# Attention and mixture-of-experts block: maxima subtracted on GpSimd, both norms on VectorE, all probability copies on ScalarE

## The chip, the cores and the metric

The kernel runs on one core of one Trainium2 chip. The metric is the device time of one execution in microseconds (us). The engines are TensorE (PE, with its weight loads as PEld), VectorE (DVE), ScalarE (ACT), GpSimd (POOL) and SyncE (SP), which issues most transfers. Each takes its instructions in the order of its own queue; between engines they are ordered by semaphores alone.

## The reference

128 sequences of 128 tokens with 256 values each go through cross attention with 16 heads of 16 values, a relative position bias and a residual, and then through a shared feed-forward layer and 16 experts, each of which takes its 16 best tokens of every sequence.

```python
def _L0_xattn_ref(query, key, value, Wq, bq, Wk, bk, Wv, bv, rel_emb):
    q = (query @ Wq + bq).reshape(B, Lq, H, dk).transpose(0, 2, 1, 3)
    k = (key @ Wk + bk).reshape(B, Lk, H, dk).transpose(0, 2, 1, 3)
    v = (value @ Wv + bv).reshape(B, Lk, H, dk).transpose(0, 2, 1, 3)
    scores = jnp.einsum('bhqd,bhkd->bhqk', q, k) / jnp.sqrt(jnp.float32(dk))
    scores = scores + rel_emb[:, rel_idx][None]
    attn = jax.nn.softmax(scores, axis=-1)
    out = jnp.einsum('bhqk,bhkd->bhqd', attn, v)
    return out.transpose(0, 2, 1, 3).reshape(B, Lq, H * dk)
...
x = x + _L0_xattn_ref(_layernorm(x), ctx, ctx, Wq, bq, Wk, bk, Wv, bv, rel_emb)
x = x + _L0_ffn_ref(_layernorm(x), gate_w, Wg, Wu, Wd, Ws_g, Ws_u, Ws_d)
```

## The kernel before

The program has two phases. `attention_phase` does the attention of one sequence ("batch" b below) after another and stores its residual rows, normed rows and router logits; `ffn_phase` reads them back for the shared layer and the experts. The change is in the first alone.

All 128 batches are written out. `batches(body)` calls each engine's own `body(b, s)` for b from -7 to 130, s = b mod 8. A body holds steps of several batches, so that the engines work on different stages at the same time: inputs are loaded seven batches ahead, the first norm is done three ahead, scores one ahead, probabilities at b, values weighted at b - 1, normed rows transposed at b - 2. The order of the calls in a body is the order of that engine's queue. No planner is involved.

The 16 heads are four groups of four. One batch goes through these steps:

- `stats_in` (VectorE, L729 and L733) takes mean and variance of the input rows, `first_roots` (GpSimd, L309 and L311) the inverse root for two batches at once, `norm_in` (GpSimd, L326) writes the normed rows `xn`. `transposes` (TensorE, L396) and `front_T` (ScalarE, L595) turn them, `project_q` (L405) and `queries` (VectorE, L738) make the queries.
- `ctx_hi` and `ctx_lo` (GpSimd, L334 and L338) split the context of two batches into a rounded part and a remainder. `project_k` (L419) multiplies half of the key columns for two batches; `keys` (VectorE, L749) evicts them from `k_ps` with two instructions, one for even and one for odd heads, the other heads' rows being set to zero by `parity`. `project_v` (L476) and `values` (ScalarE, L600) make the values.
- `scores` (TensorE, L441) fills one PSUM bank for each group, with tiles of 32 rows. `add_bias_and_max` (VectorE, L768) adds the negated bias for each head, writes `sc` and the row's extreme `nmax`. `exps` (ScalarE, L622) takes one exponential for each head, with `nmax` as the bias operand.
- `probs_T` (TensorE, L465) transposes a group's probabilities into `ring[0]` (groups 0 and 2) or `ring[1]` (groups 1 and 3). `probs_out` copies them to `pT`: ScalarE for groups 0 and 2 (L628), VectorE for 1 and 3 (L775).
- `weigh_values` (TensorE, L487, tiles of 32 columns), `outputs` (ScalarE, L633), `outputs_back` (L499) and `normalise` (VectorE, L780 and L782) make the attention's rows. `keep_residual` (GpSimd, L318) has added a bias to the input before, `residual` (GpSimd, L345) adds the two into `x1`.
- `stats_out` (VectorE, L720 and L724), `inverse_root` (GpSimd, L302 and L304) and `second_norm` (GpSimd, L353) write `x2`; `rows_T` (TensorE, L430) and `rows` (ScalarE, L616) turn it, `logits` (L513) and `logits_out` follow once in four batches. SyncE stores `x1`, `x2` and `x2T`.

Buffers that tie the queues together: `sc`, `pr`, `pT`, `x1`, `x2` and `xn` have two copies each, the score banks, `ring`, `front` and the bank shared by `k_ps` and `o_ps` one. So the scores of batch b + 1 wait for all maxima of batch b and for its keys, the probabilities of group 1 for the copy of group 3 of the batch before, and so on. `last_batches` on each engine mixes the end of the last batch with the first steps of the second phase.

Of the kernel before, what the change touches and what calls it, by code (L numbers as in the profile page):

```python
# [11 lines left out]
P = 128  # L12
DC = D // P
# [3 lines left out]
VW = 32  # L17
LW = 32
# [55 lines left out]
def attention_phase(nc, sem, sh, x, ctx_in, wq, wk, wv, bq, bk, bv, rel, gate, x1_d, xn_d, xT_d, lg_d, shared_w):  # L74

    with ExitStack() as ctx:
# [15 lines left out]
        bk_par = sb("bk_par", [P, 2, DC])  # L92
# [11 lines left out]
        qk = [sb(f"qk{k}", [P, 2, DC, 3, P]) for k in range(2)]  # L104
# [29 lines left out]
        k_ps = sh.low[:, 1, 0:2 * S].rearrange("p (b t) -> p b t", b=2)  # L134
# [39 lines left out]
        exp_done = [sem(f"exp_done{g}") for g in range(G)]  # L174
        pt_done = [sem(f"pt_done{g}") for g in range(G)]
# [26 lines left out]
        def part_slots(b, s, m, j):  # L202

            return qk[s // 2 % 2][:, :, m, j, :]
# [84 lines left out]
        def gpsimd(pool):  # L289
# [30 lines left out]
            def norm_in(b, s):  # L320
                k = s // 2 % 2
                ready, used = count(pool, pair(b, s) + 1), count(pool, b - 1)
                pool.wait_ge(par0, 4)
                pool.wait_ge(rstd1, ready)
                wait(pool, t_done, used)
                pool.tensor_scalar(xn[s % 2][:, :], xt[s % 8][:, :], mv1[k][:, s % 2, 0:1], rs1[k][:, s % 2, 0:1],  # L326
                                   ALU.subtract, ALU.mult).then_inc(xn_done, 1)

            def ctx_hi(b, s):
                loaded, used = count(pool, 16 * rounds(b, s, 4)), count(pool, b - 6)  # L330
                pool.wait_ge(par0, 4)
# [4 lines left out]
            def ctx_lo(b, s):  # L336
                pool.wait_ge(chi_done, pair(b, s) + 1)
# [9 lines left out]
            def second_norm(b, s):  # L347
                ready, used, stored = count(pool, b + 1), count(pool, b - 1), count(pool, 16 * (rounds(b, s, 2) - 1))
                pool.wait_ge(bv_ld, 16)
                pool.wait_ge(rstd2, ready)  # L350
                wait(pool, x2t_done, used)
                wait(pool, x2_st[s % 2], stored)
                pool.tensor_scalar(x2[s % 2][:, :], x1[s % 2][:, :], mv2[s % 2][:, 0:1], rs2[s % 2][:, 0:1],  # L353
                                   ALU.subtract, ALU.mult).then_inc(x2_done, 1)

            def body(b, s):
                if live(b + 3):
                    norm_in(b + 3, s + 3)
                if s % 2 == 0:
                    if live(b - 1):  # L360
                        residual(b - 1, s - 1)
                    if live(b + 4):
                        first_roots(b + 4, s + 4)
                    if live(b - 1):
                        inverse_root(b - 1, s - 1, stats2, mv2, rs2, eps2, rstd2)
                        second_norm(b - 1, s - 1)
                    if live(b + 6) and not (isinstance(b, int) and b == -6):
                        ctx_hi(b + 6, s + 6)
                else:
                    if live(b + 2):  # L370
                        keep_residual(b + 2, s + 2)
                    if live(b - 1):
                        residual(b - 1, s - 1)
                    if live(b + 3):
                        keep_residual(b + 3, s + 3)
                    if live(b - 1):
                        inverse_root(b - 1, s - 1, stats2, mv2, rs2, eps2, rstd2)
                        second_norm(b - 1, s - 1)
                    if live(b + 5) and not (isinstance(b, int) and b == -5):
                        ctx_lo(b + 5, s + 5)  # L380
# [3 lines left out]
        def tensor(pe, steps):  # L384
# [24 lines left out]
            def project_k(h, s):  # L409
# [8 lines left out]
                for n, (w, x, c) in enumerate(parts):  # L418
                    last = pe.matmul(k_ps, w[:, c, m * P:(m + 1) * P], x[s // 2 % 4][:, c, :, :],  # L419
                                     start=n == 0, stop=n == len(parts) - 1)  # L420
# [12 lines left out]
            def scores(b, s):  # L433
                pe.wait_ge(qT_done, b + 1)
                pe.wait_ge(ke_done, b - s % 2 + 2)
                for c in range(DC):
                    for g in range(G):
                        if c == 0:
                            wait(pe, max_done[g], GH * b)
                        rows = slice(32 * g, 32 * g + 32)  # L440
                        last = pe.matmul(s_ps[g][:, 2 * c:2 * c + 2, :], qk[s // 2 % 2][rows, s % 2, c, 0, :],  # L441
                                         qk[s // 2 % 2][rows, s % 2, c, 1:3, :], start=True, stop=True)
                last.then_inc(s_done, 1)

            def probs_T(b, s, g):
                pe.wait_ge(exp_done[g], GH * (b + 1))
# [70 lines left out]
            def body(b, s):  # L517
                if isinstance(b, int) and b == B - 1:
                    return last_batches()
                if isinstance(b, int) and b >= B:  # L520
                    return
                if live(b + 1):
                    scores(b + 1, s + 1)
                if live(b + 2):
                    transposes(b + 2, s + 2)
                if live(b):
                    probs_T(b, s, 0)
                    probs_T(b, s, 1)
                if live(b - 1):
                    weigh_values(b - 1, s - 1)  # L530
                if live(b + 2):
# [9 lines left out]
                if live(b):  # L541
                    probs_T(b, s, 2)
                if live(b - 2) and below(b, B + 1):
                    rows_T(b - 2, s - 2)
                if live(b):
                    probs_T(b, s, 3)

# [35 lines left out]
        def scalar(act, steps):  # L583
# [40 lines left out]

            def probs_out(b, s, g):
                act.wait_ge(pt_done[g], b + 1)
                wait(act, av_done, b - 1)
                act.activation(pT[s % 2][:, g, :, :], ring[0][:, :, :], ACT.Copy).then_inc(pT_done[g], 1)  # L628
# [18 lines left out]
            def body(b, s):  # L647
# [4 lines left out]
                if live(b):  # L652
                    exps(b, s, 1)
                if live(b + 2):
# [4 lines left out]
                if live(b):  # L659
                    exps(b, s, 2)  # L660
                    probs_out(b, s, 0)
# [972 lines left out]
```

## Time and profile before

The time is 2714.46 us, the median of three runs (2712.94 to 2716.88). The profiled execution itself took 2716.16 us, 2.3 us more than its span.

| | profiled execution |
|---|---|
| its time, its span | 2716.16 us, 2713.9 us |
| TensorE matmuls, busy | 2668.2 us, 98% |
| TensorE weight loads, busy | 2331.5 us, 86% |
| VectorE busy | 1840.1 us, 68% |
| ScalarE busy | 1532.8 us, 56% |
| GpSimd busy | 1472.6 us, 54% |
| TensorE clock granted, mean | 0.995 |

```profile
PE   8999999999999999999999999999999999999998
DVE  8999999999999996675444445555545455555553
ACT  6889888888989896433333333333333333333332
POOL 5777777777777772000000135666666666666664
```

Each digit is the busy share, in tenths, of one fortieth of the span, 68 us. The first fifteen slices are the attention phase. There three engines are busy nearly all the time; after it TensorE alone is. An engine's share over the whole span is therefore a mean over two phases with different limits, and a matmul's end is modelled, so that a busy TensorE need not be one that can't wait.

### The profile page before, as it was taken

How to read it: one execution, taken by the hardware profiler on the slowest of the kernel's cores; microseconds unless marked ns; L12 is line 12 of the kernel's file. 1: busy time of each engine (PE TensorE's matmuls, PEld its weight loads, DVE VectorE, ACT ScalarE, POOL GpSimd, SP SyncE). 2: the span in 40 equal slices, each digit the busy share in tenths (PEclk: the TensorE clock that was granted, in tenths of full speed). 3: DMA queues.
4: the chain of work that ended last, by engine and by line, in shares of the span. 5: the costliest groups of instructions: out<-in, count | busy, mean ns of one | idle time of the engine just before them, and what ended most of it. 6: DMA issues, size and time to landing. Idle time of an engine off the chain costs nothing.

```text
span 2713.9 us, 65653 instructions
## 1 busy us (share of the span) xinstructions
PE 2668.2 (98%) x22036; PEld 2331.5 (86%) x22036; DVE 1840.1 (68%) x6795; ACT 1532.8 (56%) x3853; POOL 1472.6 (54%) x1561
## 2 busy tenths in 40 slices
PE   8999999999999999999999999999999999999998
PEld 7888888888888888888888888888888888888887
DVE  8999999999999996675444445555545455555553
ACT  6889888888989896433333333333333333333332
POOL 5777777777777772000000135666666666666664
PEclk8999999999999999999999999999999999999999
DMA  4222322232223223223222234444444444444433
GB/s 124 82 87 82 91 86 89 82 95 86 83 83 93 88 84 131 98 95 100 100 97 93 93 84 83 83 85 86 82 76 83 85 84 85 82 84 84 86 61 41
DMA packets 197410, 237.27 MB, mean 87 GB/s; under 512 B 20976, under 2 KB 167792, under 8 KB 196976
## 3 DMA queue, kind: packets, MB, share of 16 engines
q1 hardware_dynamic: 146848, 165.35, 19.8%
q0 software_dynamic: 49152, 67.14, 15.6%
q8 instruction: 181, 2.97, 0.5%
q14 instruction: 125, 1.02, 0.1%
q10 hardware_dynamic: 1104, 0.79, 0.1%
HBM read 130.44 MB, written 102.76 MB: 86 GB/s over the span
## 4 chain that ended last, share of the span: by engine, by line
PE 80%; DVE 9%; issue 5%; ACT 2%; POOL 2%; DMA 0%; DVEq 0%; POOLq 0%; ACTq 0%; SPq 0%
PE bank L1135 39%; PE high L1156 20%; PE high L465 4%; DVE sc L768 3%; PE low L405 3%; PE bank L441 2%; PE high L476 2%; PE low L487 2%; PE low L1120 2%; ACT pr L622 2%; PE low L419 2%; DVE qk L749 2%; PE high L499 2%; PE low L396 1%; DVE st L720 1%
## 5 line engine op out<-in xcount | busy, mean ns | idle before, releaser
L622 ACT ACTIVATE pr<-sc,nmax 128x128 f32<-128x128 f32 x2048 | 651.9, 397 | 0.0
L1135 PE MATMUL bank<-xhi,whi 128*128 128x512 f32 x1536 | 605.4, 394 | 0.0
L1135 PE MATMUL bank<-xhi,wlo 128*128 128x512 f32 x1536 | 598.3, 390 | 0.0
L1135 PE MATMUL bank<-xlo,whi 128*128 128x512 f32 x1536 | 597.9, 389 | 0.0
L1079 POOL DMA_INDIRECT out<-yo,idx x256 | 422.7, 1651 | 297.3 <-DVE yo L1434 206.4
L1059 POOL DMA_INDIRECT inp<-normed_rows,idx x256 | 281.1, 1098 | 427.8 <-DVE xlo L1395 315.0
L1245 ACT ACTIVATE nbias<-bank 128x512 f32<-128x512 f32 x384 | 228.8, 596 | 440.2 <-PE bank L1135 440.1
L768 DVE CUSTOM_DVE_ANT_0 sc<-bank,nbias 128x128 f32<-128x128 f32 x2048 | 461.4, 285 | 2.7 <-PE bank L441 1.8
L1416 DVE TENSOR_TENSOR hlo<-nbias,hhi 128x512 fp32r<-128x512 f32 x384 | 265.9, 692 | 270.3 <-ACT hhi L1251 270.3
L1251 ACT ACTIVATE hhi<-nbias 128x512 fp32r<-128x512 f32 x384 | 243.0, 633 | 362.0 <-DVE nbias L1409 361.9
L1156 PE MATMUL high<-whi,hlo 128*128 128x256 f32 x1520 | 430.1, 283 | 0.0
L1156 PE MATMUL high<-wlo,hhi 128*128 128x256 f32 x1520 | 430.1, 283 | 0.0
L1156 PE MATMUL high<-whi,hhi 128*128 128x256 f32 x1520 | 429.8, 283 | 0.0
L1409 DVE TENSOR_TENSOR nbias<-bank,nbias 128x512 f32<-128x512 f32 x384 | 264.7, 689 | 206.3 <-ACT nbias L1245 205.8
L1135 PEld LDWEIGHTS bank<-xhi,wlo 128*128 128x128 f32 x1536 | 288.3, 188 | 61.2
L1135 PEld LDWEIGHTS bank<-xhi,whi 128*128 128x128 f32 x1536 | 288.6, 188 | 58.2 <-issue 1.7
L1135 PEld LDWEIGHTS bank<-xlo,whi 128*128 128x128 f32 x1536 | 288.8, 188 | 56.5
L465 PE MATMUL high<-ident,pr 128*128 128x128 f32 x2048 | 294.5, 277 | 3.0 <-ACT pr L622 1.0
L1156 PEld LDWEIGHTS high<-whi,hhi 128*128 128x128 f32 x1520 | 291.4, 192 | 3.9
L1156 PEld LDWEIGHTS high<-wlo,hhi 128*128 128x128 f32 x1520 | 291.4, 192 | 3.7
L1156 PEld LDWEIGHTS high<-whi,hlo 128*128 128x128 f32 x1520 | 291.4, 192 | 0.0
L465 PEld LDWEIGHTS high<-ident,pr 128*128 128x128 f32 x2048 | 228.5, 141 | 17.2 <-issue 7.8
(122 smaller groups left out, 4449.8 us busy)
## 6 DMA issues: line engine op xcount, KB each, us to landing
xt<-in_x SPq DMA_DIRECT2D x128, 128.0 KB, 2.7
ct<-in_ctx SPq DMA_DIRECT2D x64, 256.0 KB, 2.9
x_rows<-x SPq DMA_DIRECT2D x128, 128.0 KB, 2.9
normed_rows<-x SPq DMA_DIRECT2D x128, 128.0 KB, 1.9
normed_rows_transposed<-x2T SPq DMA_DIRECT2D x128, 128.0 KB, 2.1
inp<-normed_rows_transposed SPq DMA_DIRECT2D x32, 512.0 KB, 5.4
res<-x_rows SPq DMA_DIRECT2D x32, 512.0 KB, 4.8
out<-yo SPq DMA_DIRECT2D x32, 512.0 KB, 3.3
```

The costliest lines, as they stand in the source:

```text
L405: last = pe.matmul(front[:, m, :], wq_s[:, c, m * P:(m + 1) * P], xT[s % 2][:, c, :], start=c == 0, stop=c == DC - 1)
L465: last = pe.transpose(ring[g % 2][:, j, :], pr[s % 2][:, g, j, :], ident[:, :])
L622: act.activation(pr[s % 2][:, g, j, :], sc[s % 2][:, g, j, :], ACT.Exp, bias=nmax[s % 2][:, g, j:j + 1], scale=-1.0).then_inc(exp_done[g], 1)
L768: dve.tensor_tensor_reduce(out=sc[s % 2][:, g, j, :], in0=s_ps[g][:, j, :], in1=nbias[:, g, j, :], scale=1.0, scalar=-LOWEST, op0=ALU.add, ...
L1059: pool.indirect_dma_start(out=inp[q % 2][:, r, :], out_offset=None, in_=xn_rows, in_offset=bass.IndirectOffsetOnAxis(ap=idx_e[es][:, q * R ...
L1079: pool.indirect_dma_start(out=out_rows, in_=yo[q % 2][:, r, :], in_offset=None, out_offset=bass.IndirectOffsetOnAxis(ap=idx_e[es][:, q * R ...
L1135: last = pe.matmul(bank[:, :], w[k][ws][:, c * F + f * P:c * F + (f + 1) * P], x[s][:, c, :], start=m == 0, stop=m == len(parts) - 1)
L1156: last = pe.matmul(acc, h[s][:, f, r * P:(r + 1) * P], w[2][ws][:, f * D:(f + 1) * D], start=m == 0, stop=m == len(parts) - 1)
L1245: act.activation(act_g[f % 2], g_ps[f % 2][:, :], ACT.Gelu).then_inc(gelu_done, 1)
L1251: act.activation(hhi[s][:, f, :], hid[f % 2], ACT.Copy).then_inc(hhi_done, 1)
L1409: dve.tensor_tensor(hid[f % 2], u_ps[f % 2][:, :], act_g[f % 2], ALU.mult).then_inc(hid_done, 1)
L1416: dve.tensor_tensor(hlo[s][:, f, :], hid[f % 2], hhi[s][:, f, :].bitcast(fp32), ALU.subtract).then_inc(hlo_done, 1)
```

## The change

- **Maxima.** For groups 2 and 3 GpSimd subtracts the scores from the rows' extremes, in place and for four heads with one 128x512 instruction (`less_max`), and ScalarE then takes one 128x512 exponential without operands (`exp_of_less`) where it took four. Groups 0 and 1 (`EARLY`) stay as they were. `exps_in` counts the exponentials that are now one or four.
- **Norms.** `norm_in` and `second_norm` go from GpSimd to VectorE; the second one a batch later (b - 2).
- **Probability copies.** All four `probs_out` of a batch are on ScalarE. `last_batches` keeps the two on VectorE.
- **Keys.** The queries and the keys get tiles of their own, `qT` and `kT`, and `keys` is one `scalar_tensor_tensor` over even and odd heads: the PSUM bank is read twice over, the bias added and the result multiplied by `parity`. The scores read `kT` in two pieces of 128 columns instead of one of 256.
- **Orders.** On TensorE transposes stand ahead of scores, weighted values directly behind them, and the probabilities go 1, 0 and 3, 2. On VectorE the maxima go 0, 3, 1 and later 2, with the norms ahead of the first and behind the third, and input statistics are taken six ahead instead of five. ScalarE's and GpSimd's queues are in new orders too; `ctx_lo` moves to the body of `ctx_hi`.

```diff
+            def less_max(b, s, g):
+                pool.wait_ge(max_done[g], GH * (b + 1))
+                top = nmax[s % 2][:, g, :].rearrange("p (j o) -> p j o", o=1).to_broadcast([P, GH, S])
+                pool.tensor_tensor(sc[s % 2][:, g, :, :], top, sc[s % 2][:, g, :, :],
+                                   ALU.subtract).then_inc(less_done[g], 1)
...
             def residual(b, s):
                 pool.wait_ge(att_done, b + 1)
+                wait(pool, x2_done, b - 1)
...
             def body(b, s):
-                if live(b + 3):
-                    norm_in(b + 3, s + 3)
+                if live(b):
+                    less_max(b, s, 2)
+                if live(b + 1):
+                    less_max(b + 1, s + 1, 3)
                 if s % 2 == 0:
-                    if live(b - 1):
-                        residual(b - 1, s - 1)
                     if live(b + 4):
                         first_roots(b + 4, s + 4)
                     if live(b - 1):
+                        residual(b - 1, s - 1)
+                    if live(b + 6) and b > -6:
+                        ctx_hi(b + 6, s + 6)
+                    if live(b - 1):
                         inverse_root(b - 1, s - 1, stats2, mv2, rs2, eps2, rstd2)
-                        second_norm(b - 1, s - 1)
...
+                    if live(b + 6) and b > -6:
+                        ctx_lo(b + 6, s + 6)
                 else:
+                    if live(b - 1):
+                        residual(b - 1, s - 1)
                     if live(b + 2):
                         keep_residual(b + 2, s + 2)
                     if live(b - 1):
-                        residual(b - 1, s - 1)
+                        inverse_root(b - 1, s - 1, stats2, mv2, rs2, eps2, rstd2)
                     if live(b + 3):
                         keep_residual(b + 3, s + 3)
...
+                if live(b + 2):
+                    transposes(b + 2, s + 2)
                 if live(b + 1):
                     scores(b + 1, s + 1)
-                if live(b + 2):
-                    transposes(b + 2, s + 2)
-                if live(b):
-                    probs_T(b, s, 0)
-                    probs_T(b, s, 1)
                 if live(b - 1):
                     weigh_values(b - 1, s - 1)
+                if live(b):
+                    probs_T(b, s, 1)
+                    probs_T(b, s, 0)
...
+            def exp_of_less(b, s, g):
+                act.wait_ge(less_done[g], b + 1)
+                wait(act, pt_done[g], b - 1)
+                act.activation(pr[s % 2][:, g, :, :], sc[s % 2][:, g, :, :], ACT.Exp).then_inc(exp_done[g], 1)
...
                 if live(b):
                     exps(b, s, 1)
+                    exp_of_less(b, s, 3)
                 if live(b + 2):
                     front_T(b + 2, s + 2)
...
-                if live(b):
-                    exps(b, s, 2)
-                    probs_out(b, s, 0)
                 if live(b - 1):
                     outputs(b - 1, s - 1)
                 if live(b):
-                    exps(b, s, 3)
+                    probs_out(b, s, 1)
+                    probs_out(b, s, 0)
+                if live(b + 1):
+                    exps(b + 1, s + 1, 0)
+                if live(b):
+                    exp_of_less(b, s, 2)
...
+            def norm_in(b, s):
+                k = s // 2 % 2
+                dve.wait_ge(rstd1, pair(b, s) + 1)
+                wait(dve, t_done, b - 1)
+                dve.tensor_scalar(xn[s % 2][:, :], xt[s % 8][:, :], mv1[k][:, s % 2, 0:1], rs1[k][:, s % 2, 0:1],
+                                  ALU.subtract, ALU.mult).then_inc(xn_done, 1)
+
+            def second_norm(b, s):
+                dve.wait_ge(rstd2, b + 1)
+                wait(dve, x2t_done, b - 1)
+                wait(dve, x2_st[s % 2], 16 * (rounds(b, s, 2) - 1))
+                dve.tensor_scalar(x2[s % 2][:, :], x1[s % 2][:, :], mv2[s % 2][:, 0:1], rs2[s % 2][:, 0:1],
+                                  ALU.subtract, ALU.mult).then_inc(x2_done, 1)
...
-                for j in range(2):
-                    last = dve.tensor_scalar(part_slots(h, s, m, 1 + j), k_ps, parity[:, j:j + 1],
-                                             bk_par[:, j, m:m + 1], ALU.mult, ALU.add)
-                last.then_inc(ke_done, 1)
+                dve.scalar_tensor_tensor(kT[s // 2 % 2][:, m, :, :, :].rearrange("p j b t -> p j (b t)"),
+                                         k_ps.to_broadcast([P, 2, 2 * S]), bk_s[:, m:m + 1],
+                                         parity[:, :].rearrange("p (j o) -> p j o", o=1).to_broadcast([P, 2, 2 * S]),
+                                         ALU.add, ALU.mult).then_inc(ke_done, 1)
...
+                if live(b + 3):
+                    norm_in(b + 3, s + 3)
                 if live(b + 1):
                     add_bias_and_max(b + 1, s + 1, 0)
+                    add_bias_and_max(b + 1, s + 1, 3)
                     add_bias_and_max(b + 1, s + 1, 1)
-                if live(b):
-                    probs_out(b, s, 1)
-                if live(b + 1):
-                    add_bias_and_max(b + 1, s + 1, 2)
+                if live(b - 2):
+                    second_norm(b - 2, s - 2)
...
                 if live(b - 1):
                     normalise(b - 1, s - 1)
                 if live(b + 1):
-                    add_bias_and_max(b + 1, s + 1, 3)
+                    add_bias_and_max(b + 1, s + 1, 2)
                 if live(b + 3):
                     keys(b + 3, s + 3)
-                if live(b + 5):
-                    stats_in(b + 5, s + 5)
+                if live(b + 6):
+                    stats_in(b + 6, s + 6)
...
-                if live(b):
-                    probs_out(b, s, 3)
                 if live(b - 1):
                     stats_out(b - 1, s - 1)
```

## Rows read from the trace of the kernel before

**Rows 1.** Waits, 100 to 1000 us: waiter, releaser, us in total, times, longest.

```profile
POOL rs L302 <- DVE mv L724: 105.3, 114, 1.8
ACT v L600 <- PE high L476: 87.1, 113, 1.6
...
DVE qk L749 <- PE low L419: 8.8, 28, 0.3
```

**Rows 2.** VectorE's timeline, one batch: start, length, line, operation, tiles [idle before].

```profile
507.25 0.29 DVE L768 CUSTOM_DVE_ANT_0 sc<-bank,nbias 128x128 f32<-128x128 f32 x1
...
508.94 0.69 DVE L775 COPY pT<-high 128x512 f32<-128x512 f32 x1
509.55 0.28 DVE L768 CUSTOM_DVE_ANT_0 sc<-bank,nbias 128x128 f32<-128x128 f32 x1
...
510.39 0.48 DVE L738 SCALAR_TENSOR_TENSOR qk<-low,scale,bq_neg 128x256 f32<-128x256 f32 x1
510.79 0.24 DVE L780 RECIPROCAL rinv<-high 128x16 f32<-128x16 f32 x1
...
512.24 0.99 DVE L749 TENSOR_SCALAR qk<-low,parity,bk_par 128x256 f32<-128x256 f32 x2
513.15 0.42 DVE L729 BATCH_NORM_STATS2 st<-xt 128x6 f32<-128x256 f32 x1
...
515.07 0.29 DVE L768 CUSTOM_DVE_ANT_0 sc<-bank,nbias 128x128 f32<-128x128 f32 x1
```

**Rows 3.** Timeline of TensorE's weight loads, from one batch's scores to the next; logits.

```profile
513.31 0.77 PEld L441 LDWEIGHTS bank<-qk 32*128 32x128 f32 x16 [0.58 <-issue]
514.41 0.20 PEld L396 LDWEIGHTS low<-ident,xn 128*128 128x128 f32 x2 [0.33 <-issue]
...
515.66 0.81 PEld L487 LDWEIGHTS low<-pT,v 128*32 128x32 f32 x32 [0.17 <-issue]
...
520.76 0.74 PEld L441 LDWEIGHTS bank<-qk 32*128 32x128 f32 x16 [0.17 <-issue]
...
526.06 0.38 PEld L513 LDWEIGHTS high<-x2T,gate_s 128*32 128x32 f32 x16 [0.17 <-issue]
```

**Rows 4.** ScalarE's timeline: four exponentials and two copies that follow one another.

```profile
507.12 1.28 ACT L622 ACTIVATE pr<-sc,nmax 128x128 f32<-128x128 f32 x4
508.29 0.59 ACT L628 ACTIVATE pT<-high 128x512 f32<-128x512 f32 x1
508.76 0.59 ACT L633 ACTIVATE oT<-low 128x512 f32<-128x512 f32 x1
```

**Rows 5.** GpSimd's timeline: root, norm, context remainder, residual.

```profile
507.34 0.19 POOL L302 TENSOR_TENSOR rs<-mv,epsc 128x1 f32<-128x1 f32 x1 [1.58 <-DVE mv L724]
...
508.33 1.23 POOL L353 TENSOR_SCALAR x<-x,mv,rs 128x256 f32<-128x256 f32 x1 [0.17 <-POOL rs L304]
509.52 1.29 POOL L338 TENSOR_TENSOR wlo<-ct,whi 128x512 fp32r<-128x512 f32 x1
...
519.11 0.73 POOL L318 TENSOR_TENSOR xb<-xt,bv_all 128x256 f32<-128x256 f32 x1
```

**Rows 6.** Timelines of VectorE and GpSimd at 55, 8 and 1047 us.

```profile
55.35 0.66 DVE L808 CAST whi<-w_raw 128x1024 fp32r<-128x1024 f32 x1
...
55.51 0.54 POOL L302 TENSOR_TENSOR rs<-mv,epsc 128x1 f32<-128x1 f32 x1 [1.56 <-DVE mv L724]
...
8.58 0.59 DVE L801 TENSOR_SCALAR bq_neg<-bq_s 128x2 f32<-128x2 f32 x1 [1.17 <-DMA bk_s<-in_L_xattn_bk]
...
8.54 0.60 POOL L334 CAST whi<-ct 128x512 fp32r<-128x512 f32 x1
9.15 1.23 POOL L326 TENSOR_SCALAR xn<-xt,mv,rs 128x256 f32<-128x256 f32 x1
...
1047.68 1.22 DVE L1395 TENSOR_TENSOR xlo<-inp,xhi 128x1024 fp32r<-128x1024 f32 x1
...
1047.22 1.23 POOL L353 TENSOR_SCALAR x<-x,mv,rs 128x256 f32<-128x256 f32 x1 [0.17 <-POOL rs L304]
```

More of the change, by code:

```diff
@@ L17 @@
 VW = 32
+EARLY = (0, 1)
 LW = 32
@@ L103, in attention_phase @@
         xT = [sb(f"xT{s}", [P, DC, P]) for s in range(2)]
-        qk = [sb(f"qk{k}", [P, 2, DC, 3, P]) for k in range(2)]
+        qT = [sb(f"qT{k}", [P, 2, DC, P]) for k in range(2)]
+        kT = [sb(f"kT{k}", [P, DC, 2, 2, P]) for k in range(2)]
         v1 = [sb(f"v1{s}", [P, H, VW]) for s in range(2)]
@@ L133, in attention_phase @@
         front = sh.low[:, 0, :].rearrange("p (a t) -> p a t", t=P)
[L134 removed]
+        k_ps = sh.low[:, 1, 0:2 * S].rearrange("p (j n) -> p j n", j=1)
         o_ps = sh.low[:, 1, :].rearrange("p (g t) -> p g t", t=P)
@@ L174, in attention_phase @@
         exp_done = [sem(f"exp_done{g}") for g in range(G)]
+        less_done = [sem(f"less_done{g}") for g in range(G)]
         pt_done = [sem(f"pt_done{g}") for g in range(G)]
@@ L200, in pair, with exps_in @@
             return (b - s % 2) // 2
-        def part_slots(b, s, m, j):
-            return qk[s // 2 % 2][:, :, m, j, :]
+        def exps_in(g, b):
+            return GH * b if g in EARLY else b
         def sync(sp, steps):
@@ L318, in keep_residual @@
                 pool.tensor_tensor(xb[s % 4][:, :], xt[s % 8][:, :], bv_all[:, :], ALU.add).then_inc(xb_done, 1)
[L320 to L327, printed above, removed]
+            def less_max(b, s, g):
[3 more added lines that the diff above has]
+                                   ALU.subtract).then_inc(less_done[g], 1)
             def ctx_hi(b, s):
                 loaded, used = count(pool, 16 * rounds(b, s, 4)), count(pool, b - 6)
-                pool.wait_ge(par0, 4)
+                if b == 2:
+                    pool.wait_ge(chi_done, 1)
                 pool.wait_ge(c_ld[s // 2 % 2], loaded)
@@ L440, in scores @@
                         rows = slice(32 * g, 32 * g + 32)
-                        last = pe.matmul(s_ps[g][:, 2 * c:2 * c + 2, :], qk[s // 2 % 2][rows, s % 2, c, 0, :],
-                                         qk[s // 2 % 2][rows, s % 2, c, 1:3, :], start=True, stop=True)
+                        last = pe.matmul(s_ps[g][:, 2 * c:2 * c + 2, :], qT[s // 2 % 2][rows, s % 2, c, :],
+                                         kT[s // 2 % 2][rows, c, :, s % 2, :], start=True, stop=True)
                 last.then_inc(s_done, 1)
             def probs_T(b, s, g):
-                pe.wait_ge(exp_done[g], GH * (b + 1))
+                pe.wait_ge(exp_done[g], exps_in(g, b + 1))
                 if g < 2:
@@ L727, in stats_in @@
                 dve.wait_ge(x_ld[s % 8], 16 * rounds(b, s, 8))
-                wait(dve, xn_done, b - 3)
                 dve.bn_stats(st1[s % 2][:, :], xt[s % 8][:, :]).then_inc(var1, 1)
@@ L761, in add_bias_and_max @@
             def add_bias_and_max(b, s, g):
-                ready, used = count(dve, b + 1), count(dve, GH * (b - 1))
+                ready, used = count(dve, b + 1), count(dve, exps_in(g, b - 1))
                 dve.wait_ge(nbias_done, g + 1)
@@ L787, in stats_out @@
                 dve.wait_ge(x1_done, b + 1)
-                wait(dve, x2_done, b - 1)
                 stats(x1[s % 2], b, s, st2, mv2, var2, stats2)
@@ L801, in constants @@
                 dve.tensor_scalar(bq_neg[:, :], bq_s[:, :], SCALE, None, ALU.mult).then_inc(const_dve, 1)
-                for j in range(2):
-                    last = dve.tensor_scalar(bk_par[:, j, :], bk_s[:, :], parity[:, j:j + 1], None, ALU.mult)
-                last.then_inc(const_dve, 1)
             def shared_weight_parts(k):
```

41 lines of the change are left out of this document (14 added, 27 removed).

## Prediction

> **What bounds the kernel now.** I read the views in this order: the time by slices (table above), which splits the span into the attention phase, up to about 1030 us, and the expert phase behind it, where the diff changes no instruction; then, for the attention phase, the waits, and then one batch of each engine's timeline. In the waits [rows 1], 114 and 113 turns of a once-a-batch wait fit into 900 us: a batch takes 7.89 to 7.96 us, 7.93 below. VectorE waits there for 8.8 us in all, ScalarE 87.1/113 = 0.77 us a batch, GpSimd at least 105.3/114 = 0.92 us a batch, for VectorE. So VectorE holds the pace, although the page gives TensorE 98%. The timeline says the same [rows 2]: from the first maximum of a batch (507.25) to that of the next (515.07) VectorE takes 7.82 us, each instruction starting where the one before lets it. The length that counts is from start to start, as neighbours overlap.
>
> TensorE is close behind. From one batch's scores to the next it needs 7.45 us where it waits for nobody (513.31 to 520.76 in [rows 3]); the router logits, in every fourth batch, add 0.38 us and a gap of 0.17 us on each side (the row shows the one before), 0.72/4 = 0.18 us a batch. That is 7.63. So whatever VectorE is relieved of, the order of TensorE's work as it stands gives back 0.30 us a batch at most.
>
> **VectorE, part by part** (from [rows 2] unless said). Out: two copies of transposed probabilities, 0.61 us each (508.94 to 509.55; the other is the same instruction), and the two key evictions, 512.24 to 513.15, 0.91. In: one key eviction of 512 columns out of PSUM. The queries' instruction of the same kind has 256 columns and takes 0.40; a PSUM copy of 512 takes 0.61. So 0.61 at least, 0.80 at most (twice the queries'); I take 0.64, near the copy. In too: two norms, 256 columns from SBUF to SBUF. VectorE does no such thing in this phase. From below: the cast of 1024 columns, SBUF to SBUF, takes 0.66 [rows 6], a quarter is 0.17; from above: half of the pair of key evictions, 256 columns from PSUM, 0.46. I take 0.25, as the cast has the same memory at both ends. Sum: 7.82 - 1.22 - 0.91 + 0.64 + 0.50 = 6.83 (6.64 to 7.41).
>
> **ScalarE** [rows 4]. Four exponentials of 128 columns take 1.17 (507.12 to 508.29), a copy of 512 columns 0.47 (508.29 to 508.76). Eight exponentials, 2.34, become two of 512 columns: 0.94 if they cost as the copy does, 2.34 if width saves nothing; the copy is the nearest row (same columns, same engine), so 0.94. Two copies come from VectorE, 0.94. Sum -0.46; the other end, +0.94, would just eat the 0.77 it idles.
>
> **GpSimd** [rows 5]. Two norms of 1.23 go. Two subtractions of 128x512 come. Their nearest row is L338, 128x512 with two operands, 1.29; a longer end is 1.29 + 0.50 = 1.79, if the repeated maximum costs what per-partition operands seem to cost the norm (1.23 for 256 columns, against 0.73 for the two-operand L318). At 1.29 the sum is +0.12, which its idle 0.92 covers. But what stood off VectorE's path now stands on it: the exponentials of groups 2 and 3 wait for GpSimd, behind whatever is ahead of these subtractions in its queue. Group 3's exponentials come a whole ScalarE turn later and are covered by that; group 2's maxima come late in VectorE's order, but its exponentials are also put behind three copies and group 0.
>
> **TensorE** [rows 3]. The work is the same. Its pauses stand where the tile shape changes: 0.17 ahead of scores (520.76, where nothing else holds it), 0.33 behind them, 0.17 ahead of the weighted values (515.66). The new order has transposes, scores, weighted values, probabilities: the values follow the scores directly, so that 0.33 and 0.17 become one pause, taken as 0.33. That is 7.63 - 0.17 = 7.46; if it saves nothing, 7.63. Moving the second norm's store and the input loads costs nothing: they have a batch or more of buffer on SP's queue, and the loads run six batches ahead; if that cover were gone, one landing of a few us once would show, not one a batch.
>
> If nothing else came in, TensorE at 7.46 would be the bound, 0.47 a batch under today.
>
> **What does come in: VectorE and GpSimd in each other's way** [rows 6]. At 55.35 VectorE runs a cast from SBUF to SBUF, and GpSimd's one-column add, started at 55.51, takes 0.54 and ends with the cast; the same add takes 0.19 at 507.34 [rows 5]. At 8.58 it is the other way round: a VectorE instruction of two columns lasts 0.59 us and ends 0.03 after a GpSimd cast (8.54, 0.60 long). So an SBUF-to-SBUF instruction of VectorE and one of GpSimd seem not to run together. Against it stands 1047.68: a VectorE subtraction of two SBUF operands, begun 0.46 into a GpSimd norm, and neither is longer than elsewhere; but that is another kind of instruction. The two norms are the kind of the first two cases. The Trainium skill ("SBUF — State Buffer", Who interferes with whom) has this as a rule: a VectorE copy, cast or tensor_scalar in a two-port mode and a GpSimd instruction share a port pair, and the one that issues second is fully blocked until the first is done. By that rule the change would take the course worked out next; of the rows the first two agree, and the third, which the page's rule for two SBUF inputs would also forbid, does not.
>
> **The forecast: a ring through both engines.** The first norm follows the second statistics directly and gets ahead of GpSimd's root: it delays that by 0.35 (0.54 - 0.19). The second norm stands behind the maxima of groups 0, 3 and 1. Ready 0.25 + 12 x 0.21 = 2.78 us after the statistics (0.21: eight maxima from 507.25 to 508.94), it meets GpSimd, which has by then gone through: delay 0.35, root 0.99 (507.34 to 508.33), then in turn a context remainder 1.29 or a residual 0.73, mean 1.01, and the subtraction of group 2, 1.29: it ends 3.64 after the statistics, plus a hand-over between the engines, taken as 0.08, half of the 0.17 that the norm at 508.33 waits for GpSimd's own root. The norm waits 0.9. Behind it follow on VectorE: norm 0.25, queries 0.40, normalisation 0.61 (510.79 to 512.24 less four maxima), group 2's maxima 0.84, keys 0.64, both statistics 1.31 (513.15 to 515.07 less a copy): 4.05. Ring: 4.05 + 3.64 + 0.08 = 7.77 a batch, over TensorE's 7.46. Against 7.93 that is 0.16 less; over some 120 batches (128 less the first few, which wait for weights) -19 us. The profiled execution took 2716.2 us around a span of 2713.9, so 2697; it lies 1.7 above the median shown, so 2695. With the short ends (norm 0.17, keys 0.61, no delay of the root) the ring is 7.31 and TensorE binds: 2658. With long ones (norm 0.46, keys 0.80, subtraction 1.4) it is 8.25 and the kernel 38 us slower: 2753. I take the middle since the prices lie near the low rows.
>
> **Rivals.** (1) The norms do not wait: VectorE's own ports suffice, as at 1047.68. Then TensorE binds: 0.47 x 120 = 56 us less, 2658. For it: that row, and the slack in the other sums. Against it: the two-column instruction of 0.59 us.
> (2) GpSimd's next subtraction gets in ahead of the waiting norm. Group 3's maxima are done long before group 2's subtraction ends, so the next subtraction is already queued; if it takes the port, the ring grows by 1.29 to 9.06, and the kernel is 1.13 x 120 = 136 us slower, 2850; in every second batch, 8.41, 2772. It decides as soon as GpSimd has two released instructions in a row when the norm is ready. Against it: at 8.58 the VectorE instruction got in although GpSimd went on with its norm at 9.15.
> (3) The subtraction takes 1.79 because of the repeated operand: the ring is 8.27, 2755.
> That a norm gets no faster mode and thus shares nothing belongs to (1): at 0.46 VectorE needs 7.25 and TensorE still binds.
>
> **How the numbers follow.** Forecast 0.45, (1) 0.32, (2) 0.18, (3) 0.05. The range goes from under (1), 2650, to (2) in every second batch, 2775; what is left out is most of (2) and little else. A measurement here tells 0.2%, 5.4 us, from no change. Faster by more: (1) and about 0.32 of the forecast's 0.45 = 0.64; within: 0.06; slower: 0.07 of the forecast, (2) and (3) = 0.30. The forecast's own range is 2658 to 2753.
>
> **What would show it.** Right: the second norm on VectorE lasts about 1 us where a free one lasts 0.3, and GpSimd's add of one column lasts over 0.4 in most batches; TensorE's waits before scores grow; the idle of GpSimd ahead of the root shrinks. Rival 1: both norms under 0.35 us, and VectorE waits for TensorE every batch. Rival 2: second norms over 2 us. The sums are wrong if the subtraction is not near 1.29, the 512-column exponential not near 0.6, or the pause between scores and weighted values not 0.33. The forecast as a whole falls if the batch is under 7.5 or over 8.1 us.

## Result and profile after

The kernel after takes **2647.6 us** (median; 2646.6 to 2648.8) against 2715.2 for the kernel before, timed beside it: a ratio of 0.975 (95% interval 0.9735 to 0.9769). That is 67 us less, where 20 were forecast, and 2.4 us below the low end of the range. The profiled execution has a span of 2644.7 us at a mean granted clock of 0.997, which is the upper level (2.4 GHz).

The page of the kernel after, busy time by engine and the chain that ended last:

```profile
PE 2614.6 (99%) x22036; PEld 2320.6 (88%) x22036; DVE 1771.3 (67%) x6667; ACT 1508.2 (57%) x3339; POOL 1436.2 (54%) x1561
PE 95%; DVE 3%; issue 1%; POOL 0%; DMA 0%; ACT 0%; SPq 0%; DVEq 0%; ACTq 0%
```

TensorE makes up 95% of that chain, where it was 80% on the page of the kernel before. The attention phase shows it best. TensorE's weight loads in the kernel after: start, length, line, tiles, [pause before]; "bank<-kT,qT" are the scores with which a batch begins, "gate_s" the router logits. They answer to [rows 3]:

```profile
519.28 0.47 PEld L493 LDWEIGHTS high<-ident,oT 128*128 128x128 f32 x4
519.92 0.38 PEld L507 LDWEIGHTS high<-x2T,gate_s 128*32 128x32 f32 x16 [0.17 <-issue]
...
523.42 0.74 PEld L435 LDWEIGHTS bank<-kT,qT 32*128 32x128 f32 x16 [0.17 <-issue]
524.49 0.81 PEld L481 LDWEIGHTS low<-pT,v 128*32 128x32 f32 x32 [0.33 <-issue]
525.50 0.86 PEld L459 LDWEIGHTS high<-ident,pr 128*128 128x128 f32 x8 [0.20 <-issue]
...
528.97 0.19 PEld L413 LDWEIGHTS low<-whi,wlo 128*128 128x128 f32 x1
529.10 0.24 PEld L424 LDWEIGHTS low<-ident,x 128*128 128x128 f32 x2
...
530.60 0.74 PEld L435 LDWEIGHTS bank<-kT,qT 32*128 32x128 f32 x16 [0.17 <-issue]
...
537.86 0.77 PEld L435 LDWEIGHTS bank<-kT,qT 32*128 32x128 f32 x16 [0.24 <-issue]
```

From scores to scores the batch of 523.42 takes 7.18 us and the next 7.26. The 0.17 ahead of scores is the pause that stands there in any case, so the 0.24 at 537.86 holds 0.07 of waiting. Grouped by their place in each four, the 115 batches from 100 to 980 us have medians of 7.19, 7.26, 7.22 and 7.94 us (the last holds the logits), 7.41 on average, where before, counted in the same way, they took 7.94. 0.53 x 128 = 68 us, of the 69 by which the two profiled spans differ: the attention phase holds the whole gain.

The waits, 100 to 1000 us: waiter, releaser, us in total, times, longest. They answer to [rows 1]:

```profile
POOL rs L304 <- DVE mv L724: 162.3, 120, 1.8
...
ACT x2T L609 <- PE low L424: 40.6, 116, 1.0
PEld low L481 <- issue: 39.3, 119, 0.4
...
DVE sc L781 <- PE bank L435: 12.1, 50, 1.0
```

The long waits of TensorE are its pauses (39.3/119 = 0.33 ahead of the values). VectorE now waits for TensorE's scores, in every second batch or so (12.1 us, 50 times), and ScalarE for TensorE's transposes of the normed rows (L424).

VectorE's timeline over two batches, from first norm (L738) to first norm, [rows 2] before:

```profile
501.73 0.41 DVE L738 TENSOR_SCALAR xn<-xt,mv,rs 128x256 f32<-128x256 f32 x1
...
504.80 0.87 DVE L745 TENSOR_SCALAR x<-x,mv,rs 128x256 f32<-128x256 f32 x1
505.60 0.47 DVE L751 SCALAR_TENSOR_TENSOR qT<-low,scale,bq_neg 128x256 f32<-128x256 f32 x1
...
507.44 0.75 DVE L761 SCALAR_TENSOR_TENSOR kT<-low,bk_s,parity 128x512 f32<-128x512 f32 x1
508.11 0.42 DVE L728 BATCH_NORM_STATS2 st<-xt 128x6 f32<-128x256 f32 x1
...
509.33 0.41 DVE L738 TENSOR_SCALAR xn<-xt,mv,rs 128x256 f32<-128x256 f32 x1
...
512.30 0.51 DVE L745 TENSOR_SCALAR x<-x,mv,rs 128x256 f32<-128x256 f32 x1
...
516.47 0.42 DVE L738 TENSOR_SCALAR xn<-xt,mv,rs 128x256 f32<-128x256 f32 x1
```

GpSimd beside it ([rows 5] before); L325 is the subtraction of the maxima, two in a row:

```profile
502.78 0.75 POOL L320 TENSOR_TENSOR xb<-xt,bv_all 128x256 f32<-128x256 f32 x1
503.49 2.04 POOL L325 TENSOR_TENSOR sc<-nmax,sc 128x512 f32<-128x512 f32 x2
...
510.38 1.28 POOL L340 TENSOR_TENSOR wlo<-ct,whi 128x512 fp32r<-128x512 f32 x1
511.62 2.09 POOL L325 TENSOR_TENSOR sc<-nmax,sc 128x512 f32<-128x512 f32 x2
```

VectorE's two batches take 7.60 and 7.14 us, 7.37 on average: about as long as TensorE's. In the first, the second norm (L745, 504.80) starts while the second subtraction of the pair runs and lasts 0.87, until 0.14 after that ends (503.49 + 2.04 = 505.53). In the second (512.30) it waits only for the first of the pair to end (about 512.65, half of 2.09 after 511.62), takes 0.51, and gets in ahead of the second, which lasts 1.09 where the first took 1.04.

The groups of GpSimd, VectorE and ScalarE, 100 to 980 us: busy us, mean ns of one | idle before:

```profile
L325 POOL TENSOR_TENSOR sc<-nmax,sc 128x512 f32<-128x512 f32 x235 | 244.3, 1059 | 3.0 <-DVE nmax L781 3.0
L304 POOL TENSOR_TENSOR rs<-mv,epsc 128x1 f32<-128x1 f32 x119 | 35.4, 298 | 161.5 <-DVE mv L724 161.5
L745 DVE TENSOR_SCALAR x<-x,mv,rs 128x256 f32<-128x256 f32 x118 | 87.2, 739 | 0.0
L738 DVE TENSOR_SCALAR xn<-xt,mv,rs 128x256 f32<-128x256 f32 x115 | 47.6, 414 | 0.6 <-issue 0.6
L621 ACT ACTIVATE pr<-sc 128x512 f32<-128x512 f32 x236 | 148.7, 630 | 0.0
```

The first norm, which starts with no GpSimd work under way, takes 414 ns; the second, the same operation on the same size, 739. GpSimd's add (L304), which starts while the first norm runs, takes 298, where it took 190 in the kernel before. The subtraction takes 1059, where 1.29 us was put into the sum.

### The profile page after: what moved, and what is told of

It is laid out like the page before. It is cut to its first block, busy times and chain, and to the rows that moved or that the text cites. A ratio compares the mean times of both kernels' runs of the same rounds, so it can differ in the third digit from the quotient of the medians.

```text
span 2644.7 us, 64630 instructions
## 1 busy us (share of the span) xinstructions
PE 2614.6 (99%) x22036; PEld 2320.6 (88%) x22036; DVE 1771.3 (67%) x6667; ACT 1508.2 (57%) x3339; POOL 1436.2 (54%) x1561
## 4 chain that ended last, share of the span: by engine, by line
PE 95%; DVE 3%; issue 1%; POOL 0%; DMA 0%; ACT 0%; SPq 0%; DVEq 0%; ACTq 0%
PE bank L1146 40%; PE high L1167 21%; PE high L459 8%; PE bank L435 5%; PE low L481 4%; PE low L399 4%; PE high L470 3%; PE low L413 3%; PE low L1131 2%; PE high L493 2%; DVE sc L781 1%; PE low L390 1%; PE low L424 1%; PE high L507 1%; POOL out L1090 0%
## 5 line engine op out<-in xcount | busy, mean ns | idle before, releaser
L781 DVE CUSTOM_DVE_ANT_0 sc<-bank,nbias 128x128 f32<-128x128 f32 x2048 | 452.0, 286 | 13.5 <-PE bank L435 12.6
L615 ACT ACTIVATE pr<-sc,nmax 128x128 f32<-128x128 f32 x1024 | 327.7, 407 | 1.2 <-DVE nmax L781 1.2
L626 ACT ACTIVATE pT<-high 128x512 f32<-128x512 f32 x510 | 277.9, 601 | 13.1 <-PE high L459 7.0
L459 PE MATMUL high<-ident,pr 128*128 128x128 f32 x2048 | 273.7, 276 | 2.1 <-DVE att L795 1.2
```

The lines of the kernel that those rows point to most:

```text
L459: last = pe.transpose(ring[g % 2][:, j, :], pr[s % 2][:, g, j, :], ident[:, :])
L615: act.activation(pr[s % 2][:, g, j, :], sc[s % 2][:, g, j, :], ACT.Exp, bias=nmax[s % 2][:, g, j:j + 1], scale=-1.0).then_inc(exp_done[g], 1)
L626: act.activation(pT[s % 2][:, g, :, :], ring[g % 2][:, :, :], ACT.Copy).then_inc(pT_done[g], 1)
L781: dve.tensor_tensor_reduce(out=sc[s % 2][:, g, j, :], in0=s_ps[g][:, j, :], in1=nbias[:, g, j, :], scale=1.0, scalar=-LOWEST, op0=ALU.add, ...
```

## Experiments

The theory after the result: the second norm does wait for GpSimd's subtractions, as the forecast had it, but the subtraction is shorter than forecast, so the ring through both engines closes in about TensorE's own time, and TensorE sets the pace. The rivals: the norm's wait is of no account; or VectorE, not TensorE, still sets it. All times are medians in us. The steps of 5 to 6 us from after to e2, e5 and e9 are small, and the intervals overlap; the mean batch of each trace, 100 to 980 us, bears them out: 7.41 in after, 7.37 in e2, 7.38 in e5 and in e9.

| kernel | time | ratio to before, 95% interval |
|---|---|---|
| after | 2647.6 | 0.9735 to 0.9769 |
| e1: subtraction with a whole operand | 2667.3 | 0.9807 to 0.9840 |
| e2: second norm reads PSUM | 2641.4 | 0.9708 to 0.9741 |
| e3: both | 2640.0 | 0.9708 to 0.9741 |
| e4: old order on TensorE | 2802.6 | 1.0301 to 1.0336 |
| e5: logits behind the values | 2643.0 | 0.9723 to 0.9750 |
| e6: scores ahead of transposes | 2667.5 | 0.9810 to 0.9840 |
| e7: before, one key eviction | 2687.2 | 0.9881 to 0.9911 |
| e8: before, new order on TensorE | 2726.1 | 1.0026 to 1.0057 |
| e9: queries first in every second batch | 2642.0 | 0.9721 to 0.9748 |
| e10: e5 and e9 | 2634.7 | 0.9693 to 0.9719 |

### e1: a longer subtraction

```
 top = nmax[s % 2][:, g, :].rearrange(...).to_broadcast([P, GH, S])
+if b < B - 1:
+    top = nbias[:, g, :, :]
```

> The changed kernel; GpSimd's subtractions read the negated bias of the group, a full 128x512 operand, in place of the repeated row extreme (the exponentials then lack the bias; batches up to 126). Ring theory (the ring of the forecast is there, and only its subtraction was mis-sized, 1.04 us on the chip for 1.29): the subtraction takes 1.28, the ring grows by that and binds at about 7.7 us a batch in place of 7.41, 2680 to 2690 us, and second norms on VectorE wait longer than 0.74. Rival, TensorE with room (the port wait is covered with slack): the subtraction takes 1.28 and the time stays at 2648 within 5. Third: the repeated operand is not what makes it short; the subtraction stays at 1.04, and so does the time.

Measured 2667.3, 20 more than after. The groups of GpSimd and VectorE in e1:

```profile
L327 POOL TENSOR_TENSOR sc<-nbias,sc 128x512 f32<-128x512 f32 x235 | 303.5, 1312 | 1.0 <-DVE nmax L783 1.0
L747 DVE TENSOR_SCALAR x<-x,mv,rs 128x256 f32<-128x256 f32 x117 | 106.3, 908 | 0.0
```

With two whole operands of 128x512 the subtraction takes 1312 ns, what the forecast had put in; with the maximum repeated along a row it takes 1059. The norm is 169 ns longer, and 20 us / 128 = 154 ns a batch is what the kernel lost. So a longer subtraction reaches the end of the kernel; that it does so by way of the norm is what e3 shows. The theory's 2680 to 2690 was too high: it gave the subtraction's growth to each batch in full. And with the subtraction as long as the prediction had it, the kernel still takes 28 us less than the 2695 forecast.

### e2 and e3: the norm takes nothing that GpSimd wants

```
+if b < B - 3:
+    dve.tensor_scalar(x2[s % 2]..., s_ps[2][:, 0:2, :], mv2[...], rs2[...], ALU.subtract, ALU.mult)
+    return
 dve.tensor_scalar(x2[s % 2][:, :], x1[s % 2][:, :], mv2[...], rs2[...], ALU.subtract, ALU.mult)
```

In e2 the second norm reads 256 columns of a bank in PSUM in place of its input in SBUF; e3 is e2 with the edit of e1.

> The changed kernel; the second norm (up to batch 124) reads 256 columns of a score bank in PSUM in place of the residual rows in SBUF, so that it has no operand to share with GpSimd; what it normalises is then not the residual. Ring theory and rival alike: TensorE binds at 7.41 already, 2648 within 6; the norm lasts 0.54 always and none waits for GpSimd. If port waits still cost something in the changed kernel, they go: 2630 to 2640.

> Both of the two edits: full operand and second norm from PSUM. Ring theory: without the shared access the longer subtraction is off the ring, 2648 to 2656, some 30 us under the full operand alone. Rival: as the full operand alone, within 5.

Measured 2641.4 and 2640.0. e2 falls between the two ranges named for it, e3 below the 2648 to 2656 of the ring theory, and e3 is 27 us under e1, where 30 were expected. The second norm in e2 and the subtraction in e3:

```profile
L746 DVE TENSOR_SCALAR x<-bank,mv,rs 128x256 f32<-128x256 f32 x117 | 63.3, 541 | 0.0
L327 POOL TENSOR_TENSOR sc<-nbias,sc 128x512 f32<-128x512 f32 x233 | 294.7, 1286 | 1.6 <-DVE nmax L788 1.6
```

Out of PSUM the norm takes 541 ns in both, whatever runs on GpSimd. The subtraction with a whole operand (1286 ns), which cost 20 us in e1, costs nothing here. So it is the norm's access to SBUF beside GpSimd that couples the two engines, and this settles the mechanism: [rows 6] had it right in its first two cases. The Trainium skill ("SBUF — State Buffer", Who interferes with whom) says of a VectorE `tensor_scalar` in a two-port mode and a GpSimd instruction that the later of the two is held until the first is done; the norm at 504.80 in the kernel after agrees, ending 0.14 us after the subtraction, but no run here shows which mode the norm is in. The gain over after, 6 us, is about what the coupling still costs: with it gone the batches without logits take 7.19 each, TensorE's own time.

### e4: the old order on TensorE

```
+scores(b + 1);  transposes(b + 2);  probs_T(b, 1);  probs_T(b, 0);  weigh_values(b - 1)
-transposes(b + 2);  scores(b + 1);  weigh_values(b - 1);  probs_T(b, 1);  probs_T(b, 0)
```

> The changed kernel with scores ahead of transposes and the probabilities of groups 1 and 0 ahead of the weighted values on TensorE, as before. That brings one pause for the tile shape back, 0.17 us a batch. If TensorE binds in the changed kernel: 0.17 x 128 = 22 us more, 2665 to 2675. If VectorE or GpSimd binds: 2648 within 5.

Measured 2802.6, 86 us slower than the kernel before and far beyond either theory. The waits in e4, 100 to 1000 us:

```profile
ACT oT L631 <- PE low L481: 148.9, 104, 1.4
...
PEld high L459 <- ACT pr L615: 71.6, 104, 0.7
```

ScalarE's new order has the copy of the weighted values (L631) ahead of the copies of the probabilities. With the old order on TensorE the values stand behind the probabilities' transposes (L459), which wait for ScalarE's exponentials (L615), and ScalarE waits 148.9/104 = 1.43 us a batch for the values: a new ring, through ScalarE and TensorE. The run says nothing about the price of one pause. It does say that ScalarE's new order and TensorE's belong together.

### e5 and e6: is TensorE the bound?

e6 changes one pair only, so that scores stand ahead of transposes and the values stay ahead of the probabilities. e5 moves the logits directly behind the values, which have the same tile shape:

```
 weigh_values(b - 1)
+logits(b - 3)                # one batch in four; its copy on ScalarE goes ahead of `outputs`
 probs_T(b, 1);  probs_T(b, 0);  project_q(b + 2);  outputs_back(b - 1)
-logits(b - 3)
```

> The kernel after, with only scores and transposes swapped on TensorE (scores, transposes, values, probabilities): the weighted values stay ahead of the probabilities, so the ring through ScalarE that the earlier run with the whole old order showed is not there, and what is added is one change of tile shape a batch, 0.17 us. Theory 'TensorE binds after': 0.17 x 128 = 22 us more, 2669 us (2664 to 2672). Rival 'VectorE's ring binds': 2646 to 2652. If a ring like that of the whole old order forms: above 2700.

> The kernel after, with the router logits (one batch in four) directly behind the weighted values on TensorE, and their copy ahead of the outputs on ScalarE. Logits and weighted values have the same shape of tile (32 columns), so two changes of shape fall away in each four batches, where the trace of after shows pauses of 0.17 and 0.20 us. Theory 'TensorE binds after': 0.37 x 32 = 12 us less, 2636 us (2633 to 2640). Rival 'VectorE's ring of 7.38 to 7.44 us a batch binds': 2645 to 2648, no change.

e6: 2667.5, 20 more, for one added pause of 0.17 us (forecast 22). TensorE's loads in e6:

```profile
518.47 0.78 PEld L435 LDWEIGHTS bank<-kT,qT 32*128 32x128 f32 x16 [0.30 <-issue]
519.57 0.20 PEld L390 LDWEIGHTS low<-ident,xn 128*128 128x128 f32 x2 [0.33 <-issue]
...
525.82 0.74 PEld L435 LDWEIGHTS bank<-kT,qT 32*128 32x128 f32 x16 [0.17 <-issue]
```

The batch from 518.47 takes 7.35, 0.17 over the 7.18 of after: TensorE's time reaches the end of the kernel nearly one to one.

e5 gave 4.6 of its 12 us. Scores in e5:

```profile
506.48 0.77 PEld L435 LDWEIGHTS bank<-kT,qT 32*128 32x128 f32 x16 [0.39 <-issue]
...
513.68 0.74 PEld L435 LDWEIGHTS bank<-kT,qT 32*128 32x128 f32 x16 [0.17 <-issue]
...
521.40 0.74 PEld L435 LDWEIGHTS bank<-kT,qT 32*128 32x128 f32 x16 [0.17 <-issue]
```

The batch with logits takes 7.72 in place of 7.94 (513.68 to 521.40): 0.22 saved, not 0.37. And scores wait: at 506.48 the pause is 0.39 where 0.17 is its own. The medians by place are 7.18, 7.37, 7.22 and 7.72, so the second batch of four gave 0.11 of it back. That looks like VectorE, now the later of two nearly equal engines; e9 and e10 test it.

### e7 and e8: what bound the kernel before

e7 is the kernel before with the one key eviction of the change, e8 the kernel before with the change's order on TensorE (transposes, scores, values, then the probabilities).

> The kernel before, with the keys evicted by one instruction over both parities instead of two: the one part of the change that takes time off VectorE and touches no other engine. Theory 'VectorE sets the pace before': 0.24 us a batch less, x 124 = 30 us, 2685 us (2680 to 2692); TensorE's 7.63 us a batch stands below what is left. Rival 'TensorE or a ring through it sets the pace before': 2711 to 2716.

> The kernel before, with the new order on TensorE alone (transposes, scores, values, probabilities). Theory 'VectorE sets the pace before': the pauses saved on TensorE (0.17 to 0.27 us a batch) move nothing, 2711 to 2718 us. Rival 'TensorE sets it': 22 to 35 us less, 2680 to 2693. If the old order of VectorE and ScalarE doesn't go with the new one on TensorE, as the reverse pairing did not: above 2750.

e7: 2687.2, 27 us less, 30 expected. Scores in e7:

```profile
515.96 0.74 PEld L437 LDWEIGHTS bank<-kT,qT 32*128 32x128 f32 x16 [0.17 <-issue]
...
523.41 0.74 PEld L437 LDWEIGHTS bank<-kT,qT 32*128 32x128 f32 x16 [0.17 <-issue]
```

With 0.24 us taken off VectorE, TensorE runs at its old 7.45 at once (523.41 less 515.96; medians 8.44, 7.45, 7.46, 7.46). VectorE set the pace before, and TensorE stood close behind, as the prediction had it.

e8: 2726.1, 12 us more, 8 above the range of the theory (2711 to 2718): TensorE's shorter order gains nothing where VectorE sets the pace, and costs a little. VectorE's second statistics in e8, and the group of its maxima (100 to 980 us):

```profile
508.71 0.42 DVE L720 BATCH_NORM_STATS2 st<-x 128x6 f32<-128x256 f32 x1
516.53 0.42 DVE L720 BATCH_NORM_STATS2 st<-x 128x6 f32<-128x256 f32 x1
```

```profile
L768 DVE CUSTOM_DVE_ANT_0 sc<-bank,nbias 128x128 f32<-128x128 f32 x1752 | 395.0, 286 | 6.2 <-PE bank L441 5.7
```

VectorE's batch is 7.82, as in [rows 2]. TensorE's batch with logits is the long one, 8.76 against 7.73 to 7.82 for the others. Most of the 12 us shows where VectorE now waits, once in four batches: 5.7 us for scores, and 3.6 us ahead of its copies of the probabilities, of which the kernel before has next to nothing. Why was not tested.

### e9 and e10: out of the subtraction's way

In every second batch of the kernel after the norm starts some 0.7 to 0.9 us before two subtractions in a row end. e9 puts the queries (0.39 us) ahead of it there; e10 is e9 with the edit of e5.

```
-if live(b - 2):                 second_norm(b - 2)
+if s % 2 == 1 and live(b - 2):  second_norm(b - 2)
 if live(b + 2):                 queries(b + 2)
+if s % 2 == 0 and live(b - 2):  second_norm(b - 2)
```

> The kernel after, with queries and second norm swapped on VectorE in every second batch: in the trace of after the norm then begins 0.68 us before the end of two subtractions in a row and takes 0.87 us, and with the queries (step 0.39) ahead it would begin 0.3 us before their end. In the other batches, where the norm begins 0.3 us before a subtraction ends and gets in between two, nothing is moved. Theory 'TensorE is the bound and VectorE only just too late in some batches': the batches of 7.22 and 7.26 us come down to TensorE's 7.19, as they did with the norm read from PSUM: (3 x 7.19 + 7.94) / 4 = 7.38 for 7.41, 4 us less, 2643 to 2645. Rival 'the norm's wait is of no account': 2646 to 2649. Rival 'it is delayed by another GpSimd operation instead': above 2650.

> The kernel after with both: the router logits directly behind the weighted values, and in every second batch the queries ahead of the second norm. The logits alone gave 4.6 us of the 12 forecast: its logits batch fell from 7.94 to 7.72 us, but another rose from 7.26 to 7.37. Theory 'VectorE's ring took back what the logits gave': with the norm's wait shortened the three other batches come to 7.19, (3 x 7.19 + 7.72) / 4 = 7.32 for 7.41, 11 us less than after, 2637 (2635 to 2640). Rival 'the other 0.11 us is TensorE's own, moved and not saved': 2640 to 2643.

e9: 2642.0, 5.7 less than after, where 4 were forecast. The second norm in e9 and TensorE's scores in e10:

```profile
L745 DVE TENSOR_SCALAR x<-x,mv,rs 128x256 f32<-128x256 f32 x119 | 57.0, 479 | 0.0
```

```profile
509.27 0.74 PEld L435 LDWEIGHTS bank<-kT,qT 32*128 32x128 f32 x16 [0.17 <-issue]
...
511.14 0.46 PEld L509 LDWEIGHTS high<-x2T,gate_s 128*32 128x32 f32 x16
511.79 0.95 PEld L459 LDWEIGHTS high<-ident,pr 128*128 128x128 f32 x8 [0.20 <-issue]
...
516.99 0.74 PEld L435 LDWEIGHTS bank<-kT,qT 32*128 32x128 f32 x16 [0.17 <-issue]
...
524.16 0.74 PEld L435 LDWEIGHTS bank<-kT,qT 32*128 32x128 f32 x16 [0.17 <-issue]
```

A swap of two instructions takes the norm from 739 to 479 ns and gives what e2 gave: the same gain by another way, so e2's was the norm's wait and not some other effect of reading PSUM. e10 takes **2634.7**, the fastest of all: 0.9706 of before (0.9693 to 0.9719). That is the theory's side, which gave 2637 (2635 to 2640). Its batches shown take 7.72 and 7.17, with no pause over 0.17 ahead of scores; from 100 to 980 us 5 of 116 are over 0.2. So little is left but TensorE's own work. In e10 the logits give 7 us over e9, where in e5 they gave 4.6 over after: VectorE had taken back part.

## Why the prediction was wrong

**VectorE bounds before, TensorE close behind: right.** e7 and e8 show it from both sides.

**VectorE's sum, 6.83: nearly right.** Measured: 7.60 less 0.47 that the norm waits (0.80 from its start to the next instruction's, where a free one has 0.33), or 7.14 less 0.10 (0.43 from the norm's start to the next, 512.73), about 7.1; that still holds what VectorE waits for scores, 12.1/120 = 0.10 a batch. Keys take 0.67 (507.44 to 508.11; forecast 0.64), norms 0.33 (509.33 to the next instruction, 509.66; forecast 0.25 each). **ScalarE**: the wide exponential takes 630 ns; 0.6 was forecast; ScalarE doesn't bind.

**The step that failed: the ring of 7.77, first of all the subtraction in it at 1.29.** The second norm does wait for GpSimd, but the path that it waits for was summed too long, and another wait was left out. The subtraction's price was taken from one with two whole operands, and the other end was put above it (1.79), none below. It measures 1059 ns, and 1312 with a whole operand (e1): the nearest row had the right size and engine but another form of operand. The third rival had the sign of this wrong: repeating an operand makes it cheaper here. By e1 this term is worth 20 of the 47 us between the forecast's 2695 and the result. The other terms below are read from the trace; no run takes them one by one.

**The root's way to the subtraction.** The forecast took 0.35 + 0.99 = 1.34 from the statistics to the next GpSimd work; measured are 501.73 to 502.78 and 509.33 to 510.38, 1.05, the hand-over between the engines included. The add (L304) does meet the first norm, but loses 298 - 190 = 108 ns and not 350, and the 0.99 held 0.17 that the old norm waited for the root on GpSimd itself; nothing there waits for it now.

**The norm behind its wait.** The sum had 0.08 for the hand-over and the norm's 0.25 behind the subtraction. VectorE's next instruction starts 0.07 after the subtraction's end (505.53 to 505.60), in the median of the batches too: what a waiting norm has still to do is not its whole length.

**The sum of the ring.** The first subtraction was to end 3.64 after the statistics. It ends near 512.65 in the second batch shown, 3.3 after, and near 504.5 (half of 2.04 after 503.49) in the first, 2.8 after: 0.6 less on average, of which 0.29 are the root's and about 0.26 the subtraction's. With that and the norm's 0.26 (0.33 less 0.07) the ring of 7.77 shrinks to 6.9, below VectorE's own 7.1 and below TensorE's time; the wait for the first subtraction costs only the 0.10 above. What the forecast hadn't seen is the second subtraction: where the first ends early (an addition of 0.75 ahead of it, L320, not a context remainder's 1.28), the norm meets the second one and waits 0.47. That happens in every second batch, makes VectorE's two batches 7.37 on average, close to TensorE's time, and is what e9 removes.

**The signs.** Of the four signs named for the forecast one came in part: the second norm lasts 0.74 us on average. GpSimd's add takes 0.30, not over 0.4; TensorE's waits before scores fell from 31.0 to 22.3 us (100 to 1000 us, the standing pauses included); and GpSimd's idle time ahead of the root grew, from 105.3 to 162.3. The batch of 7.41 is below the 7.5 at which the forecast was to fall.

**Rival 2** had the next subtraction take its turn ahead of a norm that waits. At 512.30 the norm waits, the next subtraction is ready (its maxima stand ahead of the norm on VectorE), and the norm goes first. In the other batches the norm isn't yet there when the second subtraction starts.

**TensorE at 7.46: 0.08 too high.** It measures 7.19 and, over four batches, (3 x 7.19 + 7.94)/4 = 7.38. The pause of 0.17 is saved as forecast. Against the 7.45 of [rows 3] another 0.09 is gone, unforeseen. One step is shorter by as much, though others moved too: behind the keys' projection the next load comes 0.13 after the last (528.97 to 529.10), where other transposes now come next, and before it came after 0.22 (519.30 to 519.52).

**So** rival (1), TensorE as the bound at 2658, gave the right bound for a wrong reason (the norms do wait), and its bound was too high: 7.46 for 7.41. With 128 batches in place of 120, (7.94 - 7.41) x 128 = 68 is the gain; with rival (1)'s own numbers it was 56. The range stopped just below rival (1), leaving nothing for an error in TensorE's 7.46.

## What to carry to other kernels

Price an operation by a row with the same form of operands, not only the same size; where there is none, let the bound go to both sides. Where two engines end within a few per cent of each other, as a ring of 7.77 and a bound of 7.46, a few tenths of a microsecond in the terms decide which one sets the pace: give both outcomes room in the range, below as above. After the change, compare the same operation with and without a neighbour on the other engine (739 against 414 ns): that is where a swap of two independent instructions is worth trying.

## What the runs showed of the hardware

- A GpSimd subtraction of 128x512 took 1059 ns with one operand repeated along each row and 1312 with two whole ones.
- A VectorE norm that waits for GpSimd's SBUF access got in between two GpSimd instructions that were both ready (512.30 in the kernel after), and its wait then ended with the first; out of PSUM it took 541 ns whatever GpSimd did.
- A pause that TensorE saves at a change of tile shape isn't all saved: with the logits moved, 0.37 us of pauses went and 0.22 were gained; the blocks behind ran longer without them (logits 0.46 for 0.38, the transposes behind them 0.92 from start to start, 511.79 to 512.71, for 0.83).
